# A causal attention stage: x loaded first, batch 1 projected ahead, casts and normalisation on ScalarE, P V in column halves

**Profiler page.** How to read it: one execution, slowest core, us unless ns; L and a number is a source line. 1 busy time by engine, 2 the same in 40 slices (tenths; PEclk the granted TensorE clock), 3 DMA queues, 4 the chain that set the end, 5 groups by cost and what they waited for, 6 DMA issues and landing times. The chain is left out here.

```text
span 1280.4 us, 18754 instructions
## 1 busy us (share of the span) xinstructions
PE 858.2 (67%) x5850; PEld 470.4 (37%) x5851; DVE 828.7 (65%) x1770; ACT 564.1 (44%) x1077; POOL 308.9 (24%) x417
## 2 busy tenths in 40 slices
PE   4038966979998989983341079904568888733795
PEld 2002312323332322220341079902327565532684
DVE  5078755768877888831874034438449999979346
ACT  2003654567666777783110035502335555521454
POOL 1201633452454222230333700063000000012101
PEclk9556987998998999997665589956778999976897
DMA  3840171073017200003603112120040000000002
GB/s 107 133 65 1 50 123 37 18 142 59 26 35 143 45 27 19 19 26 97 214 1 94 51 46 59 55 56 25 0 156 12 11 12 12 2 3 0 1 2 66
DMA packets 49831, 65.73 MB, mean 51 GB/s; under 512 B 9344, under 2 KB 37632, under 8 KB 48224
## 3 DMA queue, kind: packets, MB, share of 16 engines
q1 hardware_dynamic: 47712, 60.63, 20.2%
q0 software_dynamic: 2048, 4.20, 1.1%
HBM read 36.88 MB, written 24.38 MB: 48 GB/s over the span
## 5 line engine op out<-in xcount | busy, mean ns | idle before, releaser
L545 DVE TENSOR_REDUCE p_max_slots<-p_sq 128x2 f32<-128x1024 f32 (+2 forms) x288 | 341.3, 1221 | 96.6 <-PE p_sq L419 61.5
L609 ACT ACTIVATE p_probs<-p_st 128x512 f32<-128x512 f32 x576 | 301.0, 605 | 187.6 <-PE p_st L451 187.5
L451 PE MATMUL p_st<-p_q_operands,p_k_operands 64*128 64x512 bf16 (+3 forms) x768 | 191.6, 344 | 46.3 <-issue 16.2
L405 PE MATMUL p_sq<-p_k_operands,p_q_operands 56*128 56x512 bf16 (+3 forms) x768 | 180.9, 359 | 60.7 <-DVE p_max_slots L545 42.3
L459 PE MATMUL p_o_ps<-p_probs,p_v_with_ones 128*32 128x512 f32 (+3 forms) x1536 | 164.4, 526 | 0.5 <-POOL p_probs L730 0.5
L730 POOL TENSOR_SCALAR_AFFINE_SELECT p_probs<-p_probs 128x512 f32<-128x512 f32 x128 | 78.9, 635 | 223.3 <-ACT p_probs L609 223.2
L451 PEld LDWEIGHTS p_st<-p_q_operands,p_k_operands 64*128 64x128 bf16 x768 | 51.5, 96 | 193.3 <-DVE p_max_slots L545 75.5
L1544 DVE TENSOR_SCALAR p_band_terms<-p_x 128x1024 bf16<-128x1024 f32 x128 | 79.8, 689 | 30.9 <-ACT p_x L1502 30.9
L1195 ACT ACTIVATE p_hT<-p_h_ps,ln_b 128x128 f32<-128x128 f32 x160 | 45.6, 368 | 109.8 <-PE p_h_ps L1155 109.8
L1475 PE MATMUL p_y_ps<-VP,p_pT 128*128 (+1 forms) x512 | 67.8, 288 | 30.3 <-DVE Y L1579 27.0
L1475 PEld LDWEIGHTS p_y_ps<-VP,p_pT 128*128 128x128 f32 x512 | 63.0, 200 | 52.0 <-issue 45.5
(11 more groups left out here) (211 smaller groups left out, 1389.6 us busy)
## 6 DMA issues: line engine op xcount, KB each, us to landing
heads_out<-p_o_sb SPq DMA_DIRECT2D x32, 256.0 KB, 2.0
qk_parts<-p_split SPq DMA_DIRECT2D x48, 128.0 KB, 2.4
w_all<-in_w SPq DMA_DIRECT2D x2, 2048.0 KB, 15.8
f_w<-in_f_w SPq DMA_DIRECT2D x2, 2048.0 KB, 9.8
sorted_in<-p_zeros SPq DMA_DIRECT2D x1, 2560.0 KB, 10.5
p_xs<-sorted_in SPq DMA_DIRECT2D x40, 64.0 KB, 1.8
sorted_out<-p_y SPq DMA_DIRECT2D x40, 64.0 KB, 1.6
p_q_operands<-qk_parts SPq DMA_DIRECT2D x6, 384.0 KB
```

The lines of the kernel that those rows point to most:

```text
L405: mm = pe.matmul(bank[:, m2, at:at + w], Q2[rows, buf, pair, qb * P:(qb + 1) * P], K2[rows, buf, pair, k0:k0 + w], start=(at == 0), stop=n ...
L451: mm = pe.matmul(bank[:, off:off + w], K2[rows, buf, pair, kb * P:(kb + 1) * P], Q2[rows, buf, pair, q0:q0 + w], start=True, stop=True)
L545: dve.tensor_reduce(slots[:, gg % 2, pp:GH:2, at:at + (count - 1) * step + 1:step], sq[item % 2][:, :, :].rearrange("p m (a k) -> p m a k" ...
L609: act.activation(PT[:, n % TILES, 2 * pp + m2, :], st[item % 3][:, :], ACT.Exp, scale=SCALE).then_inc(s_exp, 1)
```

**Timings so far.**

| what | before |
|---|---|
| time, median of 3 runs | 1283.45 us (1282.01 to 1284.49) |
| the profiled execution: time / span | 1282.13 us / 1280.4 us |
| mean granted TensorE clock | 0.827 |
| TensorE busy | 858.2 us (67%) |
| VectorE busy | 828.7 us (65%) |
| ScalarE busy | 564.1 us (44%) |
| GpSimd busy | 308.9 us (24%) |
| last row maxima of the stage | 554.1 us |
| VectorE starts the next stage's first operation | 597.3 us |

**Task.**

```python
q = shape_heads(x @ Wq.T)
k = shape_heads(x @ Wk.T)
v = shape_heads(x @ Wv.T)
q = q * cos + rotate_half(q) * sin
k = k * cos + rotate_half(k) * sin
scores = jnp.einsum('bhqd,bhkd->bhqk', q, k) * scale
scores = jnp.where(causal, -jnp.inf, scores)
attn = jax.nn.softmax(scores, axis=-1)
out = jnp.einsum('bhqk,bhkd->bhqd', attn, v)
return out.transpose(0, 2, 1, 3).reshape(B, S, E) @ Wo.T
```

**Patch.** All four batches of x are loaded before anything else, and the pads of the operands are stored right behind them. The first two parts of q and k of batch 0 are stored from ScalarE's queue. Batch 1 is projected ahead of the loop, its stores and loads start at units -16 and -3. The normalisation of batches 1 to 3 and the casts of their parts to bfloat16 go from GpSimd to ScalarE (for batches 2 and 3 at fixed units of the loop), and GpSimd keeps sums and differences, at fixed units too. P V is made each unit, in column halves, where it was made every second unit. The places of stores and loads are given for each batch.

```diff
 DIAGONAL = [[off for c, kb, off, w in step if kb >= 4 * c] for step in KEY_STEPS]
-PV_PARTS = [[0], [0, 1], [0], [0], [0], [0], [0], [0], [0, 1]]
+PV_HALVES = [
+    ([(0, 0, 0, 256)], [(0, 0, 256, 256)]),
+    ([(1, 0, 0, 256)], [(1, 0, 256, 128), (1, 1, 0, 128)]),
+    ([(2, 0, 0, 256)], []),
+    ([(3, 0, 0, 256), (2, 1, 0, 256)], [(3, 0, 256, 256)]),
+    ([(4, 0, 0, 256)], [(4, 0, 256, 256)]), ([(5, 0, 0, 256)], [(5, 0, 256, 256)]),
+    ([(6, 0, 0, 256)], [(6, 0, 256, 256)]), ([(7, 0, 0, 256)], [(7, 0, 256, 256)]),
+    ([(8, 0, 0, 384), (8, 1, 0, 128)], []),
+]
+PV_COUNT = [len([h for half in PV_HALVES[:j] for h in half if h]) for j in range(UNITS + 1)]
...
 
-PROJECT_AT = {1: 0, 2: 50, 3: 122}
-PROJECT_STEPS = ((2, "t"), (5, "q"), (8, "Q"), (14, "k"), (17, "K"))
+PROJECT_AT = {2: 50, 3: 122}
+PROJECT_STEPS = ((2, "t"), (5, "q"), (8, "Q"), (16, "k"), (19, "K"))
 VALUES_AT = (10, 11)
-APPLY_AT, SPLIT_AT, SPLIT_STEPS = -8, 10, 10
-STORE_AT, LOAD_AT = (22, 33), (25, 36)
+APPLY_AT = -8
+CASTS_AT = {15: 0, 22: 1, 27: 2, 35: 3}
+SPLIT_ORDER = (("sum", 0), ("rest", 0), ("sum", 1), ("third", 0), ("rest", 1), ("third", 1))
+SPLIT_STEPS = 2 * len(SPLIT_ORDER)
+SPLITS_AT = {10: 0, 12: 1, 16: 2, 18: 3, 22: 4, 24: 5, 26: 6, 28: 7, 30: 8, 32: 9, 36: 10, 38: 11}
+STORE_AT, LOAD_AT = {1: (-16, -10), 2: (82, 93), 3: (154, 165)}, {1: (-3, 1), 2: (86, 97), 3: (158, 169)}
...
             sp.dma_start(X_rows[:, 0:TB, :], rows[0]).then_inc(s_x[0], 16)
             sp.dma_start(W[:, :, :], io["l0_w"][:, 0:5, :]).then_inc(s_w, 16)
             sp.dma_start(rope[:, :, :], io["rope"]).then_inc(s_rope, 16)
-            sp.dma_start(X_rows[:, TB:2 * TB, :], rows[1]).then_inc(s_x[1], 16)
+            for b in range(1, B):
+                sp.dma_start(X_rows[:, b * TB:(b + 1) * TB, :], rows[b]).then_inc(s_x[b], 16)
+            sp.wait_ge(s_pads, 2)
+            for w, dst in enumerate((Q2, K2)):
+                for m2 in range(2):
+                    sp.dma_start(dst[64 * m2 + KD:64 * m2 + 64, :, :, :].rearrange("p u g s -> p (u g) s"),
+                                 pads[:, w, :].bitcast(BF16).unsqueeze(1).broadcast_to([HD, 2 * PAIRS, S])).then_inc(s_pad, 16)
             for w in range(2):
-                sp.wait_ge(s_cast, 2 * w + 1)
-                store_parts(0, w, 0)
-                sp.wait_ge(s_cast, 2 * w + 2)
-                store_parts(0, w, 1)
                 sp.wait_ge(s_third, w + 1)
                 store_parts(0, w, 2)
-            for w in range(2):
...
                 for m2 in range(2):
                     for run in range(len(RUNS)):
                         load_parts(0, w, m2, run, slice(2, PAIRS), s_ops[0])
-            for b in range(2, B):
-                sp.dma_start(X_rows[:, b * TB:(b + 1) * TB, :], rows[b]).then_inc(s_x[b], 16)
-            sp.wait_ge(s_pads, 2)
-            for w, dst in enumerate((Q2, K2)):
-                for m2 in range(2):
-                    sp.dma_start(dst[64 * m2 + KD:64 * m2 + 64, :, :, :].rearrange("p u g s -> p (u g) s"),
-                                 pads[:, w, :].bitcast(BF16).unsqueeze(1).broadcast_to([HD, 2 * PAIRS, S])).then_inc(s_pad, 16)
             sp.wait_ge(s_pad, 64)
             for X in range(-LEAD, NU + PV_LAG + 1):
-                for b, x0 in PROJECT_AT.items():
+                for b in range(1, B):
                     for w in range(2):
-                        if X == x0 + STORE_AT[w]:
-                            sp.wait_ge(s_split, 2 * SPLIT_STEPS * (b - 1) + SPLIT_STEPS * (w + 1))
+                        if X == STORE_AT[b][w]:
+                            sp.wait_ge(s_split, SPLIT_STEPS * (b - 1) + (8, 12)[w])
                             for i in range(3):
                                 store_parts(b, w, i)
-                        if x0 + LOAD_AT[w] <= X < x0 + LOAD_AT[w] + 4:
-                            k = X - x0 - LOAD_AT[w]
+                        if LOAD_AT[b][w] <= X < LOAD_AT[b][w] + 4:
+                            k = X - LOAD_AT[b][w]
...
-            def values(gg, part, step):
-                c, kb, off, w = KEY_STEPS[step][part]
-                tile = (UNITS * gg + step) % TILES
+            def values(gg, step, part, skip, w):
+                c, kb, off, width = KEY_STEPS[step][part]
+                tile, at = (UNITS * gg + step) % TILES, 512 - width + skip
                 for h in range(GH):
-                    mm = pe.matmul(o_ps[32 * h:32 * h + 32, 512 - w:512], Vone[:, gg % 2, kb, h, :],
-                                   PT[:, tile, h, off:off + w], start=(kb == 0), stop=(kb == (2 if c == 0 else 7)))
+                    mm = pe.matmul(o_ps[32 * h:32 * h + 32, at:at + w], Vone[:, gg % 2, kb, h, :],
+                                   PT[:, tile, h, off + skip:off + skip + w], start=(kb == 0 and skip == 0),
+                                   stop=(kb == (2 if c == 0 else 7)))
                 return mm
...
-                for part in PV_PARTS[j]:
-                    mm = values(gg, part, j)
-                if j == 3:
-                    mm = values(gg, 1, 2)
+                if not PV_HALVES[j][half]:
...
+                for step, part, skip, w in PV_HALVES[j][half]:
+                    mm = values(gg, step, part, skip, w)
                 mm.then_inc(s_pv, 1)
 
-            turned(0)
-            for what in "qQkK":
-                product(what, 0)
-            for half in range(2):
-                projected_values(0, half)
+            for b in range(2):
+                turned(b)
+                for what in "qQkK":
+                    product(what, b)
+                for half in range(2):
+                    projected_values(b, half)
             for X in range(-LEAD, NU + PV_LAG):
                 n = X + LEAD
-                if n < NU:
-                    wait_for_rows(n)
                 if 0 <= X < NU:
                     scores(X, 0)
                 if n < NU:
+                    wait_for_rows(n)
                     score_rows(n)
                 if 0 <= X < NU:
                     scores(X, 1)
...
                 done = X - PV_LAG
-                if done >= 0 and done % 2 == 0:
-                    pv(done // GROUP_UNITS, done % GROUP_UNITS // 2)
+                if done >= 0:
+                    pv(done // GROUP_UNITS, done % GROUP_UNITS // 2, done % 2)
...
                 dve.tensor_tensor(out[:, :], rot[:, w, :], split[:, w, 0, :], ALU.subtract).then_inc(s_rest, 1)
+                if w == 0:
+                    keep_turned(1)
                 dve.wait_ge(s_rest, w + 1)
                 dve.wait_ge(s_cast, 2 * w + 2)
                 dve.tensor_tensor(split[:, w, 2, :], out[:, :], split[:, w, 1, :], ALU.subtract).then_inc(s_third, 1)
-            for b in range(1, B):
-                dve.wait_ge(s_x[b], 16)
-                moments(dve, s_ln, apart["dve"], ln[b], b, lambda t: X_rows[:, b * TB + t, :])
+            dve.wait_ge(s_third, 2)
+            for what in "qQkK":
+                rotary_part(what, 1)
+                if what == "Q":
+                    row_moments(2)
+            shift_of(2)
+            row_moments(3)
+            shift_of(3)
             dve.wait_ge(s_slots, 1)
-            dve.wait_ge(s_third, 2)
             for n in range(NU):
                 row_maxima(n)
...
+            def apply_norm(b, t):
+                if t == 0:
+                    act.wait_ge(s_shift, b)
+                    act.wait_ge(s_sq, ROW_ITEM["t", b - 1] + 1)
+                act.activation(xn[:, t, :], X_rows[:, b * TB + t, :], ACT.Identity, scale=ln[b].rstd[:, t:t + 1],
+                               bias=shift[:, b, t:t + 1]).then_inc(s_xn, 1)
+
+            def cast_part(b, k):
+
+                w, i = divmod(k, 2)
+                base = SPLIT_STEPS * (b - 1)
+                if i == 0:
+                    act.wait_ge(s_split, base + (2, 6)[w])
+                    act.wait_ge(s_store[w], STORES * b)
+                    act.activation(split[:, w, 0, :], rot[:, w, :], ACT.Copy).then_inc(s_part, 1)
+                else:
+                    act.wait_ge(s_split, base + (4, 10)[w])
+                    act.activation(split[:, w, 1, :], rest[:, :], ACT.Copy).then_inc(s_part, 1)
+
+            def store_first(w, i):
+                act.wait_ge(s_cast, 2 * w + i + 1)
+                for m2 in range(2):
+                    act.dma_start(io["qk_parts"][0, w, m2, i if w == 0 else 2 - i], split[64 * m2:64 * m2 + 64, w, i, :]
+                                  ).then_inc(s_store[w], 16)
+
             root(0)
+            root(1)
             for w in range(2):
                 act.wait_ge(s_rot, w + 1)
                 act.activation(split[:, w, 0, :], rot[:, w, :], ACT.Copy).then_inc(s_cast, 1)
+                store_first(w, 0)
+                if w == 0:
+                    for t in range(TB):
+                        apply_norm(1, t)
                 act.wait_ge(s_rest, w + 1)
```

(139 more changed lines are left out.)

10 lines of the change are left out of this document (removed).

**Forecast.** VectorE's row maxima and TensorE set the stage's pace together; before it and where batch 1 joins, both idle behind transfers and issue order. 34 + 17.5 + 8 = 59.5 us off 1283.45, about 1223 us, range 1203 to 1245.

**Outcome.** The kernel now needs 3.2% less time.

The changed kernel takes 1241.43 us (median, 1239.89 to 1242.07) against 1282.73 us for the kernel before in the same comparison: ratio 0.9676, 95% interval 0.9659 to 0.9692, 41.3 us less. The profiled execution took 1239.89 us, its span is 1238.2 us and the mean granted clock 0.839.

What follows compares the result with a forecast made beforehand.

Steps and rivals of the forecast that it cites:

- The start: First row maxima on VectorE, held by late x of batches 2 and 3: from 77.2 to 43 us, 34 us earlier.
- Batch 1: VectorE's stops of 10.0 and 7.5 us go with operands loaded 40 units earlier, 17.5 us; moved operations give 8 more.
- moved work: Five VectorE operations of 1.23 us leave the loop with the waits ahead of them, some 8 us.
- P V in halves: On TensorE, up to 24 us extra cost in 16 groups, taken as cancelled by earlier rows for VectorE.
- ScalarE's extra work: Casts on ScalarE fall between exponentials that have slack, so they cost nothing.
- The way to be slower: First loads held up 34 us, halves' 24 us showing fully, exponentials held beyond 25 us left: about 1295 us; slower 0.03.

**Why the forecast held as a sum, and which of its steps failed.**

The forecast was 1223 us with a range of 1203 to 1245; the kernel took 1241.4 us. Direction and range hold, the sum behind them does not: the gain is 41.3 us, where 59.5 were summed (which gives 1224 and not 1223). That the time still fell into the range is in part luck. Two waits that no term foresaw and the part of batch 1's gain that did not come cost some 36 us against the sum, and the halves, forecast to bring nothing, gave back 17 to 20 us of it.

The main cause of the gain is the order of the transfers at the start. With x of all batches and then the pads issued ahead of the stores and loads of batch 0, and nothing else of the change, the kernel was 28.7 us faster than before (ratio 0.9776); in the change the first group's maxima end 30.0 us earlier. The second cause is P V in column halves: with whole steps put back, the changed kernel was 19.6 us slower, and 16.8 us slower than a kernel that ran beside it and equals the change in time (the change with one wait moved back). Against both stand three new waits of VectorE, of 12.7, 19.2 and 18.0 us, behind small transfers that TensorE needs; the three groups that hold them take 55.1 us more than undisturbed ones (38.2 + 45.9 + 44.8 - 3 x 24.6).

- **The start, forecast at 34 us.** Right in mechanism, 30.0 us in size. VectorE was held by x of batches 2 and 3. The maxima begin at 47.2 us, not at the 43 forecast: ScalarE's first two stores hold its queue 3.95 us, so the normalisation of batch 1 begins at 25.5 us and VectorE waits 4.2 us for the transposed result. That this wait is the whole difference is argued from its size; no run took it away. The step named x alone, which is not enough. With x alone first the maxima begin at 43.2 us, but the end of the second group's maxima comes only 17 us earlier (28.5 with the pads moved too) and the kernel gains 23 us, as the maxima rows stand behind the wait for the pads and TensorE waits 10.5 us for them.
- **Batch 1, forecast at 17.5 us of waits and 8 us of moved work.** The step "with these loaded 40 units earlier both waits should go" failed in one half, and the loads come 28 and 35 units earlier, not 40. The groups 1 to 4 came 17.7 us shorter and not 25.5. Even that is not all batch 1's: with P V in whole steps the changed kernel took 128.9 us for them, against 140.4 before, so 11.5 us belong to batch 1 and 6.2 us to the halves. The wait for batch 1's operands (7.5 us) went, but the wait behind the loads did not: it moved one group ahead and grew from 10.0 to 12.7 us. The maxima rows of group 1 were issued 15 us behind the last load of batch 1's operands and took 11.8 us (median) to land.
- **Batches 2 and 3, given no term at all.** This is the step that cost most. The change gives their loads new places too: the k operands come from units 97 and 169 on, just ahead of the maxima rows of units 103 and 175, where they came at 86 and 158 before, just behind those of units 85 and 157. The prediction read the risk of maxima rows behind operand loads off the trace for batch 1 and did not ask it of the other two. Groups 5 to 11 became 20.1 us longer (22.0 with P V in whole steps), with waits of 19.2 and 18.0 us. With the k operands of all three batches moved behind the maxima rows the changed kernel fell from a ratio of 0.9676 to 0.9436, though two waits of 6.5 and 6.9 us for those operands appeared in place of the three. So the three load places held some 31 us.
- **P V in halves, forecast to cancel.** Wrong. The cost does not show even at full clock: of the eight distances from the P V of one pair of units to that of the next outside the turn, three are 0.10 us longer (2.87 us where it was 2.77) and two over 0.2 us shorter (2.23 us where it was 2.45), together 21.4 us against 21.6. And the sum left out what the clock does at the turn. In the kernel before, TensorE idles at the turn of a group, at three of the last four turns its granted clock then falls to between 0.50 and 0.60 for some 2 us or more, and the block of P V behind the last turn takes 2.79 us, for which VectorE waits 2.2 us; at the one turn that kept the clock the block took 1.50 us. With halves the clock stays at 1.00 over an undisturbed group, and it takes 24.6 us against 26.9. Part of that, 25.3 or 25.6 against 24.6, shows also against groups that kept the clock with whole steps. The Trainium skill, TensorE: Matmul & The Clock Gate, section "What's actually happening", puts it that the default state is throttled and activity releases it. The trace agrees in direction: TensorE was busy 1.3 of 3 us over the turns of the kernel before and 2.14 of 3 us over the turns after, at which the clock stayed. That the halves keep the clock by giving TensorE work in each unit is the likely link; no run held the clock and the halves apart, and one turn with 1.31 of 3 us kept the clock too, as did one of two with 1.62 in the changed kernel with whole steps. The halves also shorten the stretch behind the last group, to which the forecast gave no term: 39.1 us, against 43.2 before and 46.0 in the changed kernel with whole steps.
- **ScalarE's extra work, forecast to have room.** Nothing shows against it: from 45 to 520 us TensorE never waits for the exponentials longer than 0.8 us at a time, and the three groups in which batch 3 is projected and cast took 94.1 us before, 92.7 us in the changed kernel with whole steps and 84.9 us in the change. No run put this work back on GpSimd, so what its move brings or costs by itself is not shown.
- **The way to be slower, 1295 us,** did not come: the pads ahead of the first loads cost nothing that shows, with the end of group 1 28.5 us earlier. Its terms do not give 1295 either: 34 + 24 + 25 us on top of 1224 are 1307.

That the maxima rows are late because of the load traffic, and not because of the one queue, is shown by two kernels. With the rows of the three groups issued from ScalarE's queue they took 17.3, 17.3 and 19.8 us from first issue to TensorE's next matmul, against 19.3, 18.8 and 19.7 us in the change, and the kernel gained 8.9 us, with groups 7 and 11, whose rows had left sooner, 8.7 and 4.3 us shorter. With the k operands issued behind the rows in the one queue the rows landed within 3.9 us. The Trainium skill, DMA: Bandwidth & Descriptors, section "Issuing engines are not separate DMA queues", says that transfers of all issuing engines run on the same 16 DMA engines and interleave; these numbers agree with it. Why such small transfers need as long as the whole of the loads ahead, rather than a share of it, was not settled.

**What to carry to other kernels.**

When bulk transfers are moved, list every small transfer that a compute engine waits for, and put the bulk behind it; here three load places cost 31 us where the whole change brought 41, and another queue brought back only 9 of them. Read the risk that one batch shows in the trace for all batches whose places change. A block of matmuls that comes right after an idle spell of TensorE is priced at the clock granted there, and splitting it into every unit can be worth more than its own overhead.

**What the runs showed of the hardware.**

- A queue of its own does not carry small transfers past loads that are under way: the six maxima rows of a group took 4.8 to 11.1 us (median; 13.5 to 16.7 us the longest) to land on a queue of their own, 11.8 to 13.5 us (longest 15.6 to 16.6) behind the loads in the one queue, and 2.0 to 3.2 us (longest 3.9) ahead of them. Three rows issued just before the loads began landed in 2.3 to 2.7 us, the three behind them in 6.9 to 13.5 us.
- About 3 us in which TensorE was busy for 1.3 were followed by a granted clock of 0.55 to 0.59 for some 4 us, and a block of matmuls of 2.79 us. Two groups earlier the same turn, with 1.31 of 3 us busy, left the clock at 1.00, the block took 1.50 us and the group 25.3 us, so the same instructions may or may not lose it.
- A wait costs more than its length: the group with the 19.2 us wait took 21.3 us more than an undisturbed one, with a granted clock of 0.78 over the 14 us that follow.
- ScalarE's first two transfers held its queue for 3.95 us, later pairs for 1.1 to 1.95 us.
